# Nine looked-up features in every half but the first, six in the first, and a later rounding of the last three tables

### What does this kernel compute?

```python
e = jnp.stack([tbl_0[ids[:, 0]], ..., tbl_25[ids[:, 25]]], axis=1)      # 2048 x 26 x 128
combined = jnp.concatenate([e, r_dense_x[:, None, :]], axis=1)          # 2048 x 27 x 128
interact = jnp.einsum('bfd,bgd->bfg', combined, combined)
z = interact[:, _TRIU_I, _TRIU_J].reshape(2048, -1)                     # 351 products
h = jnp.concatenate([z, r_dense_x], axis=1)
h = jnp.maximum(h @ W_top1 + b_top1, 0.0)                               # 479 -> 512
h = jnp.maximum(h @ W_top2 + b_top2, 0.0)                               # 512 -> 256
y = h @ W_top3                                                          # 256 -> 1
```

### What was edited?

Before, the first half looks up 5 features, and the others 9, save halves 3, 5 and 7, which gather feature 9 and look up 8. After, the first half looks up 6 (feature 1 is added), and all others 9. There are 69 lookups in place of 65, and 278 gathers in place of 286. The batches of gathered features follow; those for 8 lookups are dropped. In the first half the lookups and the turns (transposes) are woven anew, and the rounding of the last three tables moves: table 6's upper part stands behind the fifth batch of the first tile, and those of tables 7 and 8 both behind the first tile's products. VectorE's lower parts of tables 6, 7 and 8 stand together behind the sixth lookup's step. On SyncE the sixth feature's ids are now loaded ahead of table 5, as `FIRST` sets the loop.

```diff
@@ -56,36 +56,27 @@
 LP = 125
 PART = {f: LOOKED[f] // 2 for f in LF}
 PARTS = max(PART.values())
-FIRST = 5
-
-ALSO, ALSO_IN = 9, (3, 5, 7)
-
-
-def looked_in(h):
-    return LF[:FIRST] if h == 0 else [f for f in LF if f != ALSO or h not in ALSO_IN]
-
-
-LOOKS = [(h, f) for h in range(HALVES) for f in looked_in(h)]
+FIRST = 6
+LOOKS = [(0, f) for f in LF[:FIRST]] + [(h, f) for h in range(1, HALVES) for f in LF]
 IDS = 3
 
 ROOM_OF = {7: 5, 8: 6}
 BEFORE_WEIGHTS = 4
 
-UPPER_AT = {0: [2], 1: [3], 2: [4], 3: [5, 6], 4: [7]}
-LOWER_AT = {(0, 0): [1], (1, 0): [2], (2, 0): [3], (3, 0): [4], (3, 1): [5, 6], (4, 1): [7, 8]}
-
-
-
-
-FIRST_BATCHES = [(0, 3, 6, 9), (12, 15, 18, 21), (16, 19, 22, 25), (11, 14, 17, 20), (1, 4, 7), (13, 24)]
+UPPER_AT = {0: [2], 1: [3], 2: [4], 3: [5]}
+LOWER_AT = {(0, 0): [1], (1, 0): [2], (2, 0): [3], (3, 0): [4], (4, 0): [5], (5, 1): [6, 7, 8]}
+
+
+
+
+FIRST_BATCHES = [(0, 3, 6, 9), (12, 15, 18, 21), (16, 19, 22, 25), (11, 14, 17, 20), (4, 7), (13, 24)]
 BATCHES = [(0, 3, 6), (12, 15, 18, 21), (16, 19, 22, 25), (11, 14, 17, 20), (4, 24)]
-ALSO_BATCHES = [(0, 3, 6, 9), (12, 16, 20, 24), (4, 11, 18, 25), (15, 17, 19, 21), (14, 22)]
 RING = 6
-DEEP = max(len(b) for b in FIRST_BATCHES + BATCHES + ALSO_BATCHES)
+DEEP = max(len(b) for b in FIRST_BATCHES + BATCHES)
 
 
 def tile_batches(t):
-    return FIRST_BATCHES if t < HALF else ALSO_BATCHES if t // HALF in ALSO_IN else BATCHES
+    return FIRST_BATCHES if t < HALF else BATCHES
 
 
 ALL_BATCHES = [b for t in range(TILES) for b in tile_batches(t)]
@@ -102,7 +93,6 @@
 SPLITS = K1 + N1
 
 assert sorted([f for b in BATCHES for f in b] + LF) == list(range(NF))
-assert sorted([f for b in ALSO_BATCHES for f in b] + looked_in(ALSO_IN[0])) == list(range(NF))
 assert sorted([f for b in FIRST_BATCHES for f in b] + LF[:FIRST]) == list(range(NF))
 assert LP * max(LOOKED.values()) == 1250 and N2 == 2 and D == P and len(BANDS) == 9
 
@@ -131,7 +121,7 @@
     for n in range(FIRST):
         yield "L", n, 0
         yield "L", n, 1
-        if n != 2:
+        if n not in (2, 4):
             yield "T", 0, next(turns)
     for b in turns:
         yield "T", 0, b
@@ -687,6 +677,8 @@
             for kind, n, i in steps():
                 if kind == "T":
                     take_batch(n, i)
+                    if n == 0 and i == len(FIRST_BATCHES) - 2:
+                        upper_table(NL - 3)
                 elif kind == "L":
                     if i == 1:
                         take_lookup(n)
@@ -697,6 +689,7 @@
                 elif kind == "G":
                     take_round(n, i)
                     if n == 0 and i == ROUNDS - 1:
+                        upper_table(NL - 2)
                         upper_table(NL - 1)
                 elif kind == "S":
                     if n == HALVES - 1 and i == 0:
```

### Where does the old version spend its time?

One profiled execution on the slowest core, in us unless ns is written; L12 is line 12 of the kernel. 1 busy time (PEld: TensorE's weight loads), 2 busy tenths in 40 slices (PEclk: granted clock), 3 DMA queues, 4 the chain that ended last, 5 costly groups with the idle time before them and its releaser, 6 DMA issues.

```text
span 405.5 us, 14488 instructions
## 1 busy us (share of the span) xinstructions
PE 339.0 (84%) x6130; PEld 313.7 (77%) x6130; DVE 220.1 (54%) x653; ACT 158.6 (39%) x425; POOL 282.5 (70%) x298
## 2 busy tenths in 40 slices
PE   0672779988999799988999899979999999887346
PEld 0652668878989699968998898869998999686245
DVE  5496069764588456625578366726675557321011
ACT  2244343243433344243533443344424452445113
POOL 6777777777777777777777777777777777772110
PEclk9896568999999999999999999999999999999859
DMA  7988743454345442634335443635364443331200
GB/s 171 202 216 224 221 111 77 114 123 126 91 92 143 119 108 74 145 93 126 89 96 140 123 100 83 145 80 137 77 145 108 123 94 85 116 102 42 54 11 0
DMA packets 35840, 45.88 MB, mean 113 GB/s; under 512 B 18106, under 2 KB 27795, under 8 KB 35776
## 3 DMA queue, kind: packets, MB, share of 16 engines
q1 hardware_dynamic: 26197, 25.86, 22.6%
q0 software_dynamic: 9424, 19.05, 21.9%
q10 hardware_dynamic: 155, 0.05, 0.0%
HBM read 38.10 MB, written 6.82 MB: 111 GB/s over the span
## 4 chain that ended last, share of the span: by engine, by line
PE 75%; issue 6%; ACT 6%; DMA 5%; DVE 5%; POOL 1%; POOLq 0%; SPq 0%; DVEq 0%; ACTq 0%
PE look_ps L504 33%; PE gram_ps L523 16%; PE turn_ps L488 6%; PE shared_ps L530 6%; PE shared_ps L531 6%; PE shared_ps L532 6%; DVE masks L737 3%; DMA rows<-in_tbl,idx 2%; ACT xt L629 2%; ACT xt L619 2%; PE shared_ps L560 2%; DVE table_lo L724 1%; DMA xt<-in_tbl 1%; DMA pairs<-products 1%; DMA products<-gram 1%
## 5 line engine op out<-in xcount | busy, mean ns | idle before, releaser
L470 POOL DMA_INDIRECT rows<-in_tbl,idx x286 | 278.6, 974 | 88.6 <-issue 83.2
L737 DVE TENSOR_SCALAR masks<-ids_b,row_no 125x256 fp32r<-125x256 int32 x570 | 178.3, 377 | 62.5 <-PE look_ps L504 59.7
L504 PE MATMUL look_ps<-masks,table_hi 125*128 125x256 f32 x570 | 157.0, 308 | 18.3 <-DVE table_lo L724 12.5
L504 PE MATMUL look_ps<-masks,table_lo 125*128 125x256 f32 x570 | 147.0, 290 | 1.4 <-issue 1.4
L504 PEld LDWEIGHTS look_ps<-masks,table_hi 125*128 125x128 f32 x570 | 112.8, 198 | 25.8 <-issue 13.4
L504 PEld LDWEIGHTS look_ps<-masks,table_lo 125*128 125x128 f32 x570 | 113.3, 199 | 1.6 <-issue 1.6
L523 PEld LDWEIGHTS gram_ps<-xt 128*26 128x26 f32 x4096 | 62.8, 148 | 23.0 <-issue 12.4
L523 PE MATMUL gram_ps<-xt 128*26 128x26 f32 x4096 | 69.1, 220 | 13.6 <-issue 11.3
L488 PE MATMUL turn_ps<-ident,rows 128*128 128x128 f32 x286 | 47.7, 285 | 19.3 <-ACT xt L619 16.2
L619 ACT COPY xt<-turn_ps 128x512 f32<-128x512 f32 (+2 forms) x82 | 43.7, 533 | 31.4 <-PE turn_ps L488 31.3
L488 PEld LDWEIGHTS turn_ps<-ident,rows 128*128 128x128 f32 x286 | 33.8, 146 | 22.5 <-issue 18.2
(11 more groups left out here) (38 smaller groups left out, 187.6 us busy)
## 6 DMA issues: line engine op xcount, KB each, us to landing
ids_b<-in_ids_t SPq DMA_DIRECT2D x65, 125.0 KB
products<-gram SPq DMA_DIRECT2D x15, 416.0 KB, 3.0
rows<-in_tbl,idx POOLq DMA_INDIRECT x286
xt<-in_tbl SPq DMA_DIRECT2D x4, 560.0 KB
stage<-in_tbl SPq DMA_DIRECT2D x3, 448.0 KB
dense_x<-in_dense_t SPq DMA_DIRECT2D x8, 128.0 KB, 2.5
early<-in_tbl SPq DMA_DIRECT2D x2, 448.0 KB
stage<-in_w1z SPq DMA_DIRECT2D x1, 768.0 KB
```

Of the source, the lines that this page charges most:

```text
L470: pool.indirect_dma_start(rows[:, m % RING, k, :], None, tables[f], bass.IndirectOffsetOnAxis(ap=idx[:, t, f:f + 1], axis=0),).then_inc(s_ ...
L504: last = nc.tensor.matmul(look_ps[:, 0:HS], (table_hi, table_lo)[part][:, table_at[f] + e * PART[f] + k, :], masks[:, e, k, :], start=firs ...
L737: last = nc.vector.tensor_scalar(masks[:, e, k, :], ids_b[:, v % IDS, :], row_no[:, row_kind[LOOKED[f]], at:at + 1], None, ALU.is_equal)
```

### How fast was the old version?

| | before |
|---|---|
| time, median of 3 | 409.28 us (408.06 to 409.62) |
| profiled execution | 407.33 us, span 405.5 us |
| TensorE matmul busy | 339.0 us (84%) x6130 |
| VectorE busy | 220.1 us (54%) x653 |
| ScalarE busy | 158.6 us (39%) x425 |
| GpSimd busy | 282.5 us (70%) x298 |

### Did it help?

Run time went up by 1.1%.

| | before | after |
|---|---|---|
| time, median of 18 runs each | 409.45 us | 413.04 us |
| ratio to before, 95% interval | | 1.0111 (1.008 to 1.0142), about +4.5 us |
| profiled execution | 407.33 us, span 405.5 us | 413.13 us, span 411.3 us |
| TensorE busy | 339.0 us | 349.3 us |
| GpSimd busy | 282.5 us | 275.2 us |

The kernel is slower by 1.1%, 413.04 us against 411.2 us foretold and inside the range. Single runs of either kernel lie several us apart, so differences are told by the ratio with its interval. By the means of all runs the change costs 3.9 us (409.4 to 413.4 us), so 4.5 us may be somewhat high.

What follows compares the result with a forecast made beforehand. TensorE was taken to set the pace in the middle. Three added ninth lookups at +1.6 us, plus +0.3 us for the start and the end together, gave about 411.2 us, range 407.5 to 414.2.

Steps and rivals of the forecast that it cites:

- TensorE sets the pace in the middle, and GpSimd's 8 gathers fewer bring nothing: Middle of the kernel: TensorE busy 40.1 to 42.6 us of every 43.0 to 45.0; 10 us less gathering counted as nothing.
- The rival, that the gathers pace the kernel: Middle: GpSimd's 35 gathers a half fill 43.8 us; if it paces, 406 us; chance of faster overall 0.14.
- A ninth lookup costs 0.5 us a half, 1.6 us for three: Halves 3, 5 and 7: window means of 44.3 against 43.8 us, about 0.5 us a half, +1.6 us in all.
- At the start, the sixth lookup and the absent wait for a table cancel: First half: 20 added matmuls meet idle time between 31 and 42 us, ScalarE's awaited table moves away; net zero.
- One more rounding costs 1.26 us, mostly hidden: +0.3 us with the tail: Behind the first tile's products ScalarE rounds two tables, 1.26 us more, partly hidden; last tile about -0.2 us; together +0.3.
- The way named for ending slower: First half: later loads of tables 5 and 8 delay it by 3 us, giving 414 us; chance of slower overall 0.41.

### Why was the prediction right in the direction and low in the size?

The measured outcome, 1.11% slower (about 4.5 us, interval 3.3 to 5.8 us; 3.9 us by the means of all runs), has two causes of about the same size. One lies in the first half: with its part of the change alone the kernel took 1.0076 of before (1.0038 to 1.0114), about 3.1 us more (2.5 us by the means of all runs). There ScalarE rounds two tables behind the first tile's products, where it rounded one. VectorE then subtracts each rounded table from the whole one, which gives its lower part, and only behind both does it make the masks that TensorE waits for; this alone costs 1.4 us in each profile that has it. The other lies in the middle: with only the ninth lookup added in halves 3, 5 and 7 it took 1.0055 (1.0018 to 1.0092), about 2.2 us more, as each takes 1 us more of the stretch that it stands in. The forecast was +1.9 us, of which 0.3 us for the start, so most of the miss is the start. That 413.04 us lies inside 407.5 to 414.2 us says little, as that range is 6.7 us wide.

**TensorE sets the pace in the middle, and GpSimd's 8 gathers fewer bring nothing.** Right. After the change GpSimd's waits for a free buffer grew from 3.7 to 15.7 us, and TensorE's waits in the middle name no gather. The rival, that the gathers pace the kernel and 406 us is possible, fell. TensorE isn't alone, though. With three of the ninth lookups cut from 20 matmuls to 4 and their masks kept, 1.9 us of matmul starts in each were saved, and each stretch shrank by 0.6 to 0.7 us; in the one read closely TensorE then waited 1.6 us for VectorE's masks. The Trainium skill, page Perfetto Trace Analysis, section Identifying the Most-Contended Engine, says that the busy share of matmuls is a poor measure of how near TensorE is to its limit, because they are pipelined, and that the share of weight loads is one of two better ones. By the trace here, in a stretch of nine lookups the matmuls are busy 18.8 and the weight loads 16.9 of 19.3 us. When work was taken off they fell by 1.7 and 2.0 us and the stretch by 0.6 us, so neither share gave the gain: VectorE's masks were close behind.

**A ninth lookup costs 0.5 us a half, 1.6 us for three.** The mechanism was right (its matmuls partly fill waits that were there anyway), but the size was half of what was measured. The step that failed was to take it from the mean length of whole halves, 44.3 against 43.8 us, three of each. Those hold stray waits of TensorE whose length differs from half to half. Read in the stretch where the ninth lookup stands, from the second tile's products to the next half's, it is 18.3, 18.3 and 18.2 us without and 19.1, 19.4 and 19.3 us with it: 1.0 us each, 2.9 us in all. A lookup's 20 matmuls start 0.12 us apart, 2.4 us; 1.5 us of waits for the copy out of `turn_ps` (twice 0.77 us) vanish against them.

**At the start, the sixth lookup and the absent wait for a table cancel.** Nearly right. The first tile's products began at 42.3 us (42.1 before), and at 42.5 to 43.3 us in the four other kernels with six lookups. With five lookups and the wait gone they began at 38.9 us, so the sixth lookup does use up 3.4 us that would have been free.

**One more rounding costs 1.26 us, mostly hidden: +0.3 us with the tail.** This step failed, and most of the miss is here. In the four kernels with two roundings behind the first products, 24.4, 24.1, 24.1 and 22.8 us passed from the roundings to the second tile's products. In the four with one it was 21.5, 20.1, 21.4 and 20.1 us. The means differ by 3.1 us.

Of these, 1.4 us are the added table itself, and nothing hides them. Before, VectorE's lower part of the one table, and TensorE's next lookup, which waits for the masks behind it:

```profile
50.17 1.49 DVE L724 TENSOR_TENSOR table_lo<-xt,table_hi 125x1280 fp32r<-125x1280 f32 x1 [10.18 <-ACT table_hi L595]
52.99 0.55 PE L504 MATMUL look_ps<-masks,table_hi 125*128 125x256 f32 x1 [0.67 <-DVE masks L737]
```

and after, with two:

```profile
49.83 2.89 DVE L717 TENSOR_TENSOR table_lo<-xt,table_hi 125x1280 fp32r<-125x1280 f32 x2 [6.67 <-ACT table_hi L585]
54.06 0.56 PE L494 MATMUL look_ps<-masks,table_hi 125*128 125x256 f32 x1 [3.83 <-DVE masks L730]
```

From the start of the rounding to that lookup 4.12 us pass in each of the four kernels with one rounding there, and 5.53 us in each of the four with two. The prediction counted ScalarE's 1.26 us and left VectorE out, whose second lower part takes 1.4 us.

The other 1.7 us of the means come later, where TensorE ran at the low level of its clock. The table by windows of 4 us has, for the kernel after (columns: window, length, busy time of TensorE's matmuls, its weight loads, VectorE, ScalarE and GpSimd, granted clock, DMA share, GB/s):

```profile
52.00:56.00 4.00, 1.94 (x9) 1.97 (x10) 3.16 (x9) 0.43 (x2) 3.09 (x4) 0.52 1.06 310
56.00:60.00 4.00, 3.84 (x21) 3.55 (x20) 2.42 (x8) 2.15 (x4) 1.25 (x3) 0.63 0.42 115
64.00:68.00 4.00, 2.86 (x13) 2.48 (x13) 3.08 (x9) 1.02 (x3) 3.31 (x3) 0.50 0.31 72
```

for the first half's change with one of the two roundings moved between the products:

```profile
52.00:56.00 4.00, 3.18 (x22) 2.83 (x22) 3.81 (x12) 0.43 (x2) 3.10 (x3) 0.92 1.03 299
56.00:60.00 4.00, 1.73 (x13) 1.31 (x11) 2.15 (x7) 3.76 (x6) 2.83 (x3) 0.93 0.50 141
```

and for the kernel before:

```profile
52.00:56.00 4.00, 3.33 (x16) 3.06 (x16) 2.94 (x11) 0.43 (x2) 3.09 (x4) 0.50 0.39 96
64.00:68.00 4.00, 3.10 (x24) 2.71 (x23) 3.79 (x13) 1.63 (x5) 3.09 (x4) 0.96 0.27 62
```

The clock, third from the end, is 0.52 and 0.63 after, against 0.92 and 0.93 with the rounding moved. It has two levels, 2.4 GHz at 1.00 and 1.2 GHz at 0.50. At the low level matmuls of a lookup start 0.21 us apart instead of 0.12, and from the start of the lookup behind the wait to the start of the next 4.3 us pass in place of 3.0 us. The Trainium skill has the same two levels and says that they are set by how busy the engine has lately been (page TensorE: Matmul & The Clock Gate, section What's actually happening). These rows agree in part: after, that lookup runs at the low level behind a wait of 3.8 us, and with the rounding moved it runs at the high one behind a wait of 0.8 us. But the kernel before, which waited only 0.7 us there, was at the low level too, as it had been at least since 36 us. So this lookup is not what sets after apart from before. What does is the stretch from 64 us on, where after is at 0.50 and before at 0.96: the same 16 matmuls of another lookup and the transposes woven in take 4.6 us from 66.0 us, in place of 3.2 us from 64.9 us. The place of such low stretches doesn't follow the roundings: a kernel with one rounding left there has one at 66 to 69 us too, and the kernel with two roundings and five lookups has none there.

The added table costs 1.4 us in every profile, then, while the clock's share was not isolated and is in part chance. Moving one rounding alone took the kernel with only the first half's change from 2.5 us over before to level with it, by the means of all runs (by its ratio 0.9932, 0.9876 to 0.9989, from 5 of 12 runs).

**The way named for ending slower,** the later loads of tables 5 and 8 delaying the first half by 3 us, gave nearly the right time, 414 us, by the wrong road; that was luck. Table 5's load did hold ScalarE for 3.6 us, but the products still began on time. Table 8 was there when ScalarE came to it.

Left open: whether the whole change is mended by the moved rounding. With it the window from the first to the third tile's products shrinks by 2.4 us, but the time over 4 runs, 1.0107 (1.0036 to 1.0179), doesn't separate from the change's own.

### What carries over to other kernels?

Price an added piece in the shortest stretch that holds it, not by the mean of whole periods, when waits of varying length stand in them. Follow added work through every engine that must handle its result: here a second rounding on ScalarE brought a second subtraction on VectorE, and only behind it came the masks. Work between the last matmul of one piece and the first of the next that has nothing to wait behind is on the path at full length; put it between two pieces for which the other engine has buffers. Where an engine is relieved in a tight weave, look first at who is 1 us behind it.

### What did the runs show of the hardware?

TensorE stands idle with cause "issue" for 0.3 to 4.4 us within most runs of the 26-column products, 11 to 15 us in all in each of the eight profiles, and in no other kind of matmul for nearly as long. The last such wait within the first tile's products ends at 47.3 to 51.2 us: also where the products began 3.2 us earlier, at 38.9 us, it ended at 47.3 us, and took back most of that gain.

The places of these waits are fixed, and their lengths are not. Of the first tile's 256 products 11 are left behind that wait in each of the three kernels with five lookups in the first half, and 31 in each of the five with six; the sixth lookup puts 20 more matmuls ahead. In the third tile it is 92 and 111. So the place follows how many instructions TensorE has been given. In six of the eight profiles that wait in the first half falls into a time when the DMA engines are busy to a share of 0.83 to 1.08 (0.83 in the kernel with 4.4 us); but a wait of 2.1 us in the kernel after stands at a share of 0.15. That the engine waits for its instructions to arrive would fit the places, but no run here shows it. Whether these waits are why single runs of one kernel lie up to 8 us apart (404.8 to 412.8 us) was not tried.
